# Cross attention and two local-attention layers: another order of VectorE's instructions in each step of the cross attention

## The chip, the cores and the metric

The kernel runs on one core of a Trainium2 chip. Its engines work side by side, each through its own instructions in order, and meet through semaphores: TensorE (PE in the profile; PEld are its weight loads), VectorE (DVE), ScalarE (ACT), GpSimd (POOL) and SyncE (SP), which here only issues DMAs. The metric is the device time of one execution in microseconds; the time before is the median of 3 runs.

## The reference

The input is 32 sequences of 128 tokens with 128 channels, x, and a context of the same shape. First comes a cross attention with 16 heads of 8 channels, added to x, then a normalisation and two layers (local attention with 8 heads of 64 channels and a window of 64, and a gated feed-forward), added again.

```python
def _layernorm(x, axis=-1, eps=1e-05):
    m = jnp.mean(x, axis=axis, keepdims=True)
    v = jnp.var(x, axis=axis, keepdims=True)
    return (x - m) / jnp.sqrt(v + eps)

# cross attention: query is the normalised x, key and value are the context
q = proj(query, Wq, bq)
k = proj(key, Wk, bk)
v = proj(value, Wv, bv)
q = q * cos + rotate_half(q) * sin
k = k * cos + rotate_half(k) * sin
attn = jnp.einsum('bhqd,bhkd->bhqk', q, k) * scale
attn_w = jax.nn.softmax(attn, axis=-1)
out = jnp.einsum('bhqk,bhkd->bhqd', attn_w, v)

x = x + _L0_xattn_ref(_layernorm(x, axis=-1), ctx_1024, ctx_1024, ...)
x = x + _L0_ffn_ref(_layernorm(x, axis=-1), ...)   # two layers
```

## The kernel before

One sequence is one tile of 128 tokens by 128 channels. The program is a software pipeline over steps t, written out in full, with one function per engine. The cross attention takes nine phases (X_STAT to X_Y, 0 to 8): in step t an engine does phase p of sequence t - p, so that up to nine sequences are in work at once. The helper `active(p)` is true where sequence t - p exists. The first layer begins at step 35, when the cross attention drains (steps 34 to 39); its steps, those of its feed-forward and of the second layer follow in the same loop. Nothing schedules: on each engine the order is that of the source, and each function waits by `wait_ge` for the semaphores that it needs.

In one step TensorE does, in this order: scores(0), project(1) for k, maxima_T, project_v, project_out, scores(1), project(0) for q, tokens_T, weigh. A scores group is 32 score products for half of the heads of one sequence, interleaved with the other half of the sequence two steps older, which is computed anew, transposed and less its row maxima. It waits for five semaphores (L359 to L375): q (x_q, from rotate_q on VectorE), k (x_k, from GpSimd), ScalarE's exponentials (x_exp), the transposed maxima (x_topc) and VectorE's row maxima (x_max), since the PSUM banks are shared. scores(0) needs both row maxima of the step before, scores(1) that of scores(0).

VectorE's part in a step: `maxima(half)` (L967) reduces 1024 scores a partition to 8 maxima; `rotate_q` (L975) multiplies the projected q, out of PSUM, by the rotation table and writes what the next step's scores(0) reads; `stats(0..2)` (L946, L949, L953) are mean and variance of a new sequence, `normalise` (L960) applies them one step later; `residual` (L995) adds project_out's result to x; `stats2(0..2)` (L1003, L1006, L1010) and `normalise_y` (L1016) are the same as stats and normalise for the normalisation ahead of the layers; `inv_sums` and `o_norm` (L982, L988) finish the weighted values after weigh, at the end of the step. In steps 14 to 16 `prepare` (L1047) follows: it splits the first layer's projection weights into a high and a low part (L1051, L1054) and scales the tables (L1059).

GpSimd in a step: rotate_k (L1289), add_bo (L1296), inv_std (L1283, needs stats(2)), split_maxima (L1306 to L1312, needs both maxima; maxima_T of the next step reads it), inv_std2 (L1319, needs stats2(2)). weigh on TensorE waits for the residual of its step.

Of the kernel before, what the change touches and what calls it, by code (L numbers as in the profile page):

```python
# [24 lines left out]
def after(signal, g, k=None):  # L25

    return (g + LEAD) * signal.per + (signal.per if k is None else k)
# [8 lines left out]
def build(nc, ins, out):  # L36
# [28 lines left out]
    X_STAT, X_IN, X_QK, X_S, X_TOP, X_ST, X_PV, X_OUT, X_Y = range(9)  # L65
# [22 lines left out]
    with ExitStack() as ctx:  # L88
# [137 lines left out]
        def bc(ap, shape):  # L226
            return ap.to_broadcast(shape)
# [16 lines left out]
        def chunk_of(g):  # L244
            return [lo <= g < hi for lo, hi in CHUNKS].index(True)
# [656 lines left out]
        def _(eng):  # L902
# [38 lines left out]
            def step_x(t, active):  # L941
                def stats(k):
                    b = t % 2
                    if k == 0:
                        eng.wait_ge(x_in[chunk_of(t)], 32)
                        eng.bn_stats(st[:, b, :], x_all[:, t, :]).then_inc(x_stat.sem, 1)  # L946
                    if k == 1:
                        eng.wait_ge(x_stat.sem, after(x_stat, t))
                        eng.bn_aggr(mv[:, b, :], st[:, b, :]).then_inc(x_mv.sem, 1)  # L949
                    if k == 2:  # L950
                        eng.wait_ge(x_mv.sem, after(x_mv, t))
                        eng.wait_ge(x_rstd.sem, after(x_rstd, t - 2))
                        eng.tensor_scalar(ve[:, b, :], mv[:, b, 1:2], EPS, None, ALU.add).then_inc(x_ve.sem, 1)  # L953

                def normalise():
                    s = t - X_IN
                    b = s % 2
                    eng.wait_ge(x_rstd.sem, after(x_rstd, s))
                    eng.wait_ge(x_tr.sem, after(x_tr, s - 2))
                    eng.tensor_scalar(xn[:, b, :], x_all[:, s, :], mv[:, b, 0:1],  # L960
                                      rstd[:, b, :], ALU.subtract, ALU.mult).then_inc(x_norm.sem, 1)

                def maxima(half):
                    s = t - X_S
                    eng.wait_ge(x_s.sem, after(x_s, s, half + 1))
                    eng.wait_ge(x_topp.sem, after(x_topp, s - 2))
                    eng.tensor_reduce(top[:, s % 2, 8 * half:8 * half + 8],  # L967
                                      ps[:, 2 * half:2 * half + 2, :].rearrange("p a (n k) -> p (a n) k", k=128),
                                      AX.X, ALU.max).then_inc(x_max.sem, 1)

                def rotate_q():
                    s = t - X_QK
                    eng.wait_ge(x_qp.sem, after(x_qp, s))
                    eng.wait_ge(x_st.sem, after(x_st, s - QKB))
                    eng.tensor_tensor(qT[:, s % QKB, :, :], ps[:, BQ, :].rearrange("p (n t) -> p n t", t=128),  # L975
                                      bc(tabx[:, 0:1, :], [128, SLABS, 128]), ALU.mult).then_inc(x_q.sem, 1)

                def inv_sums():
                    s = t - X_PV
                    eng.wait_ge(x_pv.sem, after(x_pv, s))  # L980
                    eng.wait_ge(x_o.sem, after(x_o, s - 1))
                    eng.reciprocal(rsx[:, :], ps[:, BO, 128:256]).then_inc(x_rsum.sem, 1)  # L982

                def o_norm():
                    s = t - X_PV
                    eng.wait_ge(x_rsum.sem, after(x_rsum, s))
                    eng.wait_ge(x_wo.sem, after(x_wo, s - 2))
                    eng.tensor_tensor(oT[:, (s % 2) * 128:(s % 2 + 1) * 128], ps[:, BO, 0:128], rsx[:, :],  # L988
                                      ALU.mult).then_inc(x_o.sem, 1)

                def residual():
                    s = t - X_OUT
                    eng.wait_ge(x_wo.sem, after(x_wo, s))
                    eng.wait_ge(x_bo.sem, after(x_bo, s))
                    eng.tensor_tensor(x_all[:, s, :], ps[:, BO, 256:384], x_all[:, s, :], ALU.add)\  # L995
                       .then_inc(x_res.sem, 1)

                def stats2(k):
                    s = t - X_OUT
                    b = s % 2  # L1000
                    if k == 0:
                        eng.wait_ge(x_res.sem, after(x_res, s))
                        eng.bn_stats(st2[:, b, :], x_all[:, s, :]).then_inc(x_stat2.sem, 1)  # L1003
                    if k == 1:
                        eng.wait_ge(x_stat2.sem, after(x_stat2, s))
                        eng.bn_aggr(mv2[:, b, :], st2[:, b, :]).then_inc(x_mv2.sem, 1)  # L1006
                    if k == 2:
                        eng.wait_ge(x_mv2.sem, after(x_mv2, s))
                        eng.wait_ge(x_rstd2.sem, after(x_rstd2, s - 2))
                        eng.tensor_scalar(ve2[:, b, :], mv2[:, b, 1:2], EPS, None, ALU.add).then_inc(x_ve2.sem, 1)  # L1010

                def normalise_y():
                    s = t - X_Y
                    b = s % 2
                    eng.wait_ge(x_rstd2.sem, after(x_rstd2, s))
                    eng.tensor_scalar(y_all[:, s, :], x_all[:, s, :],  # L1016
                                      mv2[:, b, 0:1], rstd2[:, b, :], ALU.subtract, ALU.mult).then_inc(y_in.sem, 1)

                if active(X_IN):
                    normalise()  # L1020
                if active(X_Y):
                    normalise_y()
                if active(X_STAT):
                    stats(0)
                if active(X_S):
                    maxima(0)
                if active(X_STAT):
                    stats(1)
                if active(X_OUT):
                    residual()  # L1030
                if active(X_STAT):
                    stats(2)
                if active(X_OUT):
                    stats2(0)
                if active(X_QK):
                    rotate_q()
                if active(X_OUT):
                    stats2(1)
                if active(X_S):
                    maxima(1)  # L1040
                if active(X_OUT):
                    stats2(2)
                if active(X_PV):
                    inv_sums()
                    o_norm()
# [212 lines left out]
            for t in range(END):  # L1258
                step_x(t, within(t))
                for layer in range(LAYERS):  # L1260
                    if PREP[layer] <= t < PREP[layer] + 3:
                        prepare(layer, t - PREP[layer])
                    step_l(layer, t - L_AT[layer])
                    step_f(layer, t - F_AT[layer])
# [188 lines left out]
```

## Time and profile before

| | |
|---|---|
| time, median of 3 runs | 1051.06 us (1049.92 to 1052.41) |
| the profiled execution | 1050.7 us |
| its span, first to last instruction | 1048.9 us |
| PE busy | 949.2 us (90%) |
| DVE busy | 866.1 us (83%) |
| ACT busy | 640.3 us (61%) |
| POOL busy | 568.9 us (54%) |

The cross attention takes about the first 290 us, some 8 us a step; the two layers take the rest. Busy shares are means over stages with different limits: in the cross attention PE is the busiest engine, in the local attention DVE is. An instruction's line number is that of the kernel before; in the changed kernel the numbers behind L1043 are one less.

### The profile page before, as it was taken

The numbers are of one execution on the slowest core, as the hardware profiler recorded it, in microseconds if no ns is written. First come the engines' busy times: TensorE is split into PE (matmuls) and PEld (weight loads), VectorE is DVE, ScalarE is ACT, GpSimd is POOL, SyncE is SP. The second block draws the span as 40 slices with busy tenths as digits, with TensorE's granted clock in tenths as the row PEclk, the third lists the DMA queues.
The fourth block names the chain that finished last, engine by engine and source line by source line (L and its number), as shares of the span: only waits on it lengthen the run. The fifth ranks groups of instructions, "written<-read, shape, count | busy, mean of one in ns | idle before, by whom it ended". The sixth has DMA issues, their size and how long they took to land.

```text
span 1048.9 us, 32639 instructions
## 1 busy us (share of the span) xinstructions
PE 949.2 (90%) x12268; PEld 838.3 (80%) x12390; DVE 866.1 (83%) x2021; ACT 640.3 (61%) x1291; POOL 568.9 (54%) x616
## 2 busy tenths in 40 slices
PE   4899899999978999999999899789999999998998
PEld 3788788888856777777777799767777777777998
DVE  3576766677669999999999677699999999997775
ACT  2344434434437777777777566477777777775664
POOL 2444434444346766666666343367766666664553
PEclk9999999999989999999999999999999999999999
DMA  7100000000000000000000000000000000000011
GB/s 214 44 3 2 18 23 3 3 3 3 2 1 2 2 2 2 2 2 2 2 2 2 12 2 2 21 1 2 2 2 2 2 2 2 2 2 1 22 32 32
DMA packets 17754, 12.60 MB, mean 12 GB/s; under 512 B 4884, under 2 KB 16064, under 8 KB 17600
## 3 DMA queue, kind: packets, MB, share of 16 engines
q1 hardware_dynamic: 17600, 10.50, 3.7%
q8 instruction: 102, 1.67, 0.7%
q14 instruction: 52, 0.43, 0.1%
HBM read 8.40 MB, written 2.10 MB: 10 GB/s over the span
## 4 chain that ended last, share of the span: by engine, by line
PE 36%; POOL 36%; issue 22%; DVE 3%; ACT 1%; SPq 1%; DMA 0%; POOLq 0%; DVEq 0%
POOL t L1345 19%; POOL rn L1354 17%; PE ps L656 7%; PE ps L397 6%; PE ps L446 5%; PE ps L343 5%; PE ps L671 4%; PE ps L352 3%; DVE top L967 1%; PE ps L633 1%; PE ps L641 1%; PE ps L416 1%; PE ps L422 1%; PE ps L596 0%; PE ps L560 0%
## 5 line engine op out<-in xcount | busy, mean ns | idle before, releaser
L1345 POOL TENSOR_TENSOR t<-raw,tab 128x512 f32<-128x512 f32 x128 | 195.2, 1546 | 100.0 <-ACT raw L798 90.0
L1354 POOL TENSOR_TENSOR rn<-ssc,nhalf 128x16 f32<-128x16 f32 x64 | 188.0, 2937 | 82.4 <-DVE ssc L1102 82.3
L710 ACT ACTIVATE probX<-ps 128x1024 f32<-128x1024 f32 x64 | 65.6, 1024 | 133.2 <-PE ps L352 133.2
L798 ACT ACTIVATE raw<-ps 128x1024 f32<-128x1024 f32 x64 | 65.6, 1025 | 116.2 <-PE ps L490 116.2
L488 PE MATMUL ps<-wr,hr 128*128 128x512 f32 x192 | 87.1, 454 | 40.0 <-issue 26.0
L656 PE MATMUL ps<-hTf,w 128*128 128x128 f32 (+1 forms) x768 | 98.6, 278 | 0.0
L1224 DVE SCALAR_TENSOR_TENSOR hid<-ps,b,gate 128x128 f32<-128x128 f32 (+1 forms) x192 | 58.6, 342 | 41.7 <-PE ps L656 38.9
L352 PE MATMUL ps<-qT,kT 32*128 32x128 f32 x1024 | 92.3, 297 | 0.0
L1375 POOL TENSOR_TENSOR rstd<-ve,nhalf 128x1 f32<-128x1 f32 x64 | 36.2, 566 | 100.7 <-DVE ve L1204 100.7
L656 PEld LDWEIGHTS ps<-hTf,w 128*128 128x128 f32 (+1 forms) x768 | 88.1, 179 | 0.0
L1128 DVE TENSOR_REDUCE top<-ps 128x4 f32<-128x512 f32 x128 | 82.0, 682 | 6.2 <-PE ps L547 6.2
L1084 DVE TENSOR_TENSOR t<-raw,tab 128x1024 f32<-128x1024 f32 x64 | 86.5, 1352 | 0.0
L343 PE MATMUL ps<-kT,qT 32*128 32x128 f32 x1024 | 74.7, 282 | 10.9 <-DVE top L967 8.1
L547 PEld LDWEIGHTS ps<-kT 64*128 64x128 f32 x1024 | 62.1, 187 | 27.1 <-issue 27.1
L975 DVE TENSOR_TENSOR qT<-ps,tabx 128x512 f32<-128x512 f32 x32 | 22.1, 692 | 74.1 <-PE ps L397 74.1
L572 PEld LDWEIGHTS ps<-vl,probX 128*64 128x64 f32 x2048 | 65.6, 139 | 21.9 <-issue 21.1
L1119 DVE TENSOR_TENSOR rot<-t,rn 128x1024 f32<-128x1024 f32 x64 | 79.6, 1244 | 3.4 <-issue 3.4
L343 PEld LDWEIGHTS ps<-kT,qT 32*128 32x128 f32 x1024 | 64.1, 187 | 22.6 <-issue 20.2
L1137 DVE TENSOR_TENSOR qT<-ps,top 128x512 f32<-128x512 f32 x128 | 81.8, 679 | 0.0
L488 PEld LDWEIGHTS ps<-wr,hr 128*128 128x128 f32 x192 | 37.0, 193 | 53.7 <-issue 34.0
L821 ACT ACTIVATE kT<-ps 128x1024 f32<-128x1024 f32 x64 | 65.8, 1028 | 23.0 <-PE ps L531 22.9
L829 ACT ACTIVATE qT<-qT 128x512 f32<-128x512 f32 x128 | 74.1, 633 | 9.0 <-DVE qT L1137 9.0
(134 smaller groups left out, 2735.5 us busy)
## 6 DMA issues: line engine op xcount, KB each, us to landing
out_dram<-x_all SPq DMA_DIRECT2D x8, 256.0 KB, 2.3
wqkv<-L_ffn_wqkv_dram SPq DMA_DIRECT2D x2, 768.0 KB, 6.8
w<-L_ffn_w_dram SPq DMA_DIRECT2D x2, 341.0 KB
x_all<-x_dram SPq DMA_DIRECT2D x1, 512.0 KB, 5.9
y_all<-ctx_dram SPq DMA_DIRECT2D x1, 512.0 KB, 7.3
wol<-L_ffn_wo_dram SPq DMA_DIRECT2D x2, 256.0 KB, 4.4
x_all<-x_dram SPq DMA_DIRECT2D x1, 256.0 KB, 3.4
y_all<-ctx_dram SPq DMA_DIRECT2D x1, 256.0 KB, 3.7
```

The costliest lines, as they stand in the source:

```text
L343: return eng.matmul(ps[:, j, n * 128:(n + 1) * 128], qT[r, b, n, :], kT[r, b, n, :], start=True, stop=True)
L352: return eng.matmul(ps[:, j, n * 128:(n + 1) * 128], kT[r, b, n, :], qT[r, b, n, :], start=False, stop=True)
L488: eng.matmul(dst, hr[:, b, 0, :], wr[:, 0, w], start=True, stop=False)
L656: mm = eng.matmul(ps[0:rows(j), FB_UP[b][half], j * 128:(j + 1) * 128], w1[:, lo:lo + rows(j)], hTf[:, b, :], start=True, stop=True)
L821: eng.activation(qkT[:, b, :], ps[:, LB_S:LB_S + 2, :].rearrange("p a b -> p (a b)"), ACT.Copy)\
L829: eng.activation(p, p, ACT.Exp, scale=SCALE_L).then_inc(l_exp.sem, 1)
L1084: eng.tensor_tensor(t1[:, b, :, :].rearrange("p a (h d) -> p a h d", d=DL), raw[:, b, :, :].rearrange("p a (h d) -> p a h d", d=DL), bc(ta ...
L1119: eng.tensor_tensor(rot[:, b, :].rearrange("p (h d) -> p h d", d=DL), t1[:, b, :, :].rearrange("p a (h d) -> p (a h) d", d=DL), bc(rn[:, b ...
L1128: eng.tensor_reduce(top[:, b, c * CH:(c + 1) * CH], ps[:, LB_S + c, :].rearrange("p (h k) -> p h k", k=128), AX.X, ALU.max)\
L1137: eng.tensor_tensor(prob[:, b, c * CH:(c + 1) * CH, :], ps[:, LB_S + c, :].rearrange("p (h k) -> p h k", k=128), bc(top[:, b, c * CH:(c + ...
L1345: eng.tensor_tensor(w[:, :, :, dst], r[:, :, :, src], bc(tab[:, 1:4:2, dst].unsqueeze(2), [128, 2, HL, H2]), ALU.mult)\
L1354: eng.tensor_tensor(rn[:, b, :], ssc[:, b, :], nhalf[:, :], ALU.pow).then_inc(l_rn.sem, 1)
```

## The change

Only the order in which VectorE's function calls the pieces of one cross-attention step is changed.

```diff
--- before.py
+++ after.py
@@ -1016,30 +1016,29 @@
                     eng.tensor_scalar(y_all[:, s, :], x_all[:, s, :],
                                       mv2[:, b, 0:1], rstd2[:, b, :], ALU.subtract, ALU.mult).then_inc(y_in.sem, 1)
 
+                if active(X_S):
+                    maxima(0)
                 if active(X_IN):
                     normalise()
+                if active(X_OUT):
+                    residual()
                 if active(X_Y):
                     normalise_y()
+                if active(X_OUT):
+                    stats2(0)
                 if active(X_STAT):
                     stats(0)
-                if active(X_S):
-                    maxima(0)
-                if active(X_STAT):
-                    stats(1)
-                if active(X_OUT):
-                    residual()
-                if active(X_STAT):
-                    stats(2)
-                if active(X_OUT):
-                    stats2(0)
-                if active(X_QK):
-                    rotate_q()
                 if active(X_OUT):
                     stats2(1)
                 if active(X_S):
                     maxima(1)
                 if active(X_OUT):
                     stats2(2)
+                if active(X_STAT):
+                    stats(1)
+                    stats(2)
+                if active(X_QK):
+                    rotate_q()
                 if active(X_PV):
                     inv_sums()
                     o_norm()
```

VectorE in a steady step before, from the first instruction behind o_norm to the last ahead of inv_sums (xn is the output of normalise, y_all of normalise_y, st and mv belong to stats, st2 and mv2 to stats2, top is a maximum, qT the rotated q):

```order
L960 TENSOR_SCALAR xn<-x_all,mv,rstd 128x128
L1016 TENSOR_SCALAR y_all<-x_all,mv2,rstd2 128x128
L946 BN_STATS st<-x_all 128x6
L967 TENSOR_REDUCE top<-ps 128x8
L949 BN_AGGR mv<-st 128x2
L995 TENSOR_TENSOR x_all<-ps,x_all 128x128
L953 TENSOR_SCALAR ve<-mv 128x1
L1003 BN_STATS st2<-x_all 128x6
L975 TENSOR_TENSOR qT<-ps,tabx 128x512
L1006 BN_AGGR mv2<-st2 128x2
L967 TENSOR_REDUCE top<-ps 128x8
L1010 TENSOR_SCALAR ve2<-mv2 128x1
```

And now:

```order
L967 TENSOR_REDUCE top<-ps 128x8
L960 TENSOR_SCALAR xn<-x_all,mv,rstd 128x128
L995 TENSOR_TENSOR x_all<-ps,x_all 128x128
L1016 TENSOR_SCALAR y_all<-x_all,mv2,rstd2 128x128
L1003 BN_STATS st2<-x_all 128x6
L946 BN_STATS st<-x_all 128x6
L1006 BN_AGGR mv2<-st2 128x2
L967 TENSOR_REDUCE top<-ps 128x8
L1010 TENSOR_SCALAR ve2<-mv2 128x1
L949 BN_AGGR mv<-st 128x2
L953 TENSOR_SCALAR ve<-mv 128x1
L975 TENSOR_TENSOR qT<-ps,tabx 128x512
```

The first maximum moved past normalise, normalise_y and stats(0) to the front; the second one stands ahead of rotate_q instead of behind it; rotate_q is last; normalise_y stands behind residual.

VectorE at the end of step 15 and the start of step 16, where the weight preparation (wr) stands between two steps, before:

```order
L1054 TENSOR_TENSOR wr<-wqkv,whi 128x1536
L960 TENSOR_SCALAR xn<-x_all,mv,rstd 128x128
L1016 TENSOR_SCALAR y_all<-x_all,mv2,rstd2 128x128
L946 BN_STATS st<-x_all 128x6
L967 TENSOR_REDUCE top<-ps 128x8
```

And now:

```order
L1053 TENSOR_TENSOR wr<-wqkv,whi 128x1536
L967 TENSOR_REDUCE top<-ps 128x8
L960 TENSOR_SCALAR xn<-x_all,mv,rstd 128x128
L995 TENSOR_TENSOR x_all<-ps,x_all 128x128
L1016 TENSOR_SCALAR y_all<-x_all,mv2,rstd2 128x128
```

The preparation stays where it was; what follows it first is the maximum.

## Rows read from the trace of the kernel before

**Rows 1.** TensorE to DMA by stretch (start:end length, busy us (instructions), granted clock), steady part.
```profile
200.00:250.00 50.00, 47.64 (x1015) 44.16 (x1029) 34.68 (x85) 20.81 (x37) 21.47 (x49) 1.00 0.01 3
```

**Rows 2.** Timeline, one steady step: start, duration, instruction, [idle before it].
```profile
201.48 1.19 DVE L967 TENSOR_REDUCE top<-ps 128x8 f32<-128x1024 f32 x1
...
202.79 0.18 PEld L343 LDWEIGHTS ps<-kT,qT 32*128 32x128 f32 x1 [0.21 <-issue]
...
204.12 0.34 DVE L960 TENSOR_SCALAR xn<-x_all,mv,rstd 128x128 f32<-128x128 f32 x1
...
204.37 0.34 DVE L1016 TENSOR_SCALAR y_all<-x_all,mv,rstd 128x128 f32<-128x128 f32 x1
...
204.83 1.21 DVE L967 TENSOR_REDUCE top<-ps 128x8 f32<-128x1024 f32 x1
...
205.61 0.30 PEld L422 LDWEIGHTS ps<-wx,oT 128*128 128x128 f32 x2
...
206.14 0.29 DVE L995 TENSOR_TENSOR x_all<-ps,x_all 128x128 f32<-128x128 f32 x1
206.15 0.22 PEld L343 LDWEIGHTS ps<-kT,qT 32*128 32x128 f32 x2 [0.24 <-issue]
...
206.26 1.27 POOL L1289 TENSOR_TENSOR kT<-kraw,tabx 128x512 f32<-128x512 f32 x1 [1.96 <-ACT kraw L718]
...
208.95 0.69 DVE L975 TENSOR_TENSOR qT<-ps,tabx 128x512 f32<-128x512 f32 x1 [2.19 <-PE ps L397]
...
210.95 0.22 PEld L343 LDWEIGHTS ps<-kT,qT 32*128 32x128 f32 x2 [0.21 <-issue]
```

**Rows 3.** Timeline, weight loads ahead of scores(1) in step 32.
```profile
262.78 0.30 PEld L422 LDWEIGHTS ps<-wx,oT 128*128 128x128 f32 x2
...
263.20 0.19 PEld L343 LDWEIGHTS ps<-kT,qT 32*128 32x128 f32 x2
```

**Rows 4.** Timeline, filling: steps 4 to 7, VectorE and weight loads.
```profile
32.25 0.69 DVE L975 TENSOR_TENSOR qT<-ps,tabx 128x512 f32<-128x512 f32 x1 [2.10 <-PE ps L397]
...
32.85 1.22 DVE L967 TENSOR_REDUCE top<-ps 128x8 f32<-128x1024 f32 x1
...
34.19 0.22 PEld L343 LDWEIGHTS ps<-kT,qT 32*128 32x128 f32 x2 [1.99 <-issue]
...
37.21 0.19 PEld L343 LDWEIGHTS ps<-kT,qT 32*128 32x128 f32 x2
...
41.91 0.22 PEld L343 LDWEIGHTS ps<-kT,qT 32*128 32x128 f32 x2 [2.00 <-issue]
...
51.28 0.19 PEld L343 LDWEIGHTS ps<-kT,qT 32*128 32x128 f32 x2 [0.20 <-issue]
```

**Rows 5.** Timeline, first loads of score groups in steps 15 to 17.
```profile
120.67 0.18 PEld L343 LDWEIGHTS ps<-kT,qT 32*128 32x128 f32 x1 [1.11 <-issue]
...
130.50 0.22 PEld L343 LDWEIGHTS ps<-kT,qT 32*128 32x128 f32 x2 [1.90 <-issue]
...
136.90 0.19 PEld L343 LDWEIGHTS ps<-kT,qT 32*128 32x128 f32 x2 [0.20 <-issue]
...
140.82 0.22 PEld L343 LDWEIGHTS ps<-kT,qT 32*128 32x128 f32 x2 [0.83 <-issue]
```

**Rows 6.** Timeline, draining: step 34, scores(1) and its row maxima.
```profile
279.14 0.22 PEld L343 LDWEIGHTS ps<-kT,qT 32*128 32x128 f32 x2 [1.13 <-issue]
...
280.44 1.23 DVE L967 TENSOR_REDUCE top<-ps 128x8 f32<-128x1024 f32 x1 [0.67 <-PE ps L343]
```

**Rows 7.** Busy time by stretch, two stretches with another granted clock.
```profile
43.70:47.00 3.30, 3.30 (x29) 3.01 (x32) 0.98 (x3) 1.88 (x4) 0.76 (x1) 0.50 0.00 0
132.40:135.70 3.30, 3.30 (x38) 2.88 (x41) 1.68 (x3) 1.11 (x2) 0.00 (x0) 0.50 0.02 5
```

**Rows 8.** Timeline, last layer: an addition on GpSimd, a normalisation on VectorE.
```profile
971.50 0.46 POOL L1380 TENSOR_TENSOR x_all<-x_all,y_all 128x128 f32<-128x128 f32 x1
971.57 0.47 DVE L1211 TENSOR_SCALAR xn<-ybf,mv,rstd 128x128 f32<-128x128 f32 x1 [0.46 <-POOL rstd L1375]
```

## The prediction

> **What bounds the kernel now.** The change touches the cross-attention stage alone, so I read that stage first, by its busy times: in its steady part TensorE is busy for 47.64 of 50 us at the full granted clock, VectorE for 34.68 [rows 1]. TensorE bounds the stage, and a gain can only come from what is idle on it. So the second view is the weight loads in order of time, which show an idle time more sharply than the overlapping matmuls. One step runs from the load at 202.79 to that at 210.95, 8.16 us, with scores(0) at the start and scores(1) at 206.15; I count positions in a step from 202.79 [rows 2]. Loads stand idle for 0.21 before scores(0) and for 0.24 before scores(1). Both begin 0.12 after a VectorE row maximum ends (201.48 + 1.19 = 202.67; 204.83 + 1.21 = 206.04), as a waiting engine does. How much of the two gaps is waiting? Step 32 tells: no statistics stand ahead of its maxima(0), and the load of scores(1) follows the last load before it (262.78 + 0.30) by 0.12 instead of 0.24 [rows 3]. Before scores(0), 0.20 remain even in step 7 and step 17 (51.28 and 136.90), where the idle time is the same though VectorE's work is arranged otherwise [rows 4, 5]. So the steady step waits for VectorE for 0.12 + 0.01, no more; the rest is the time of the five semaphore waits themselves.
>
> Larger waits lie outside the steady part: 1.99 and 2.00 while the pipeline fills [rows 4], 1.11, 1.90 and 0.83 in the three steps after VectorE's weight preparation [rows 5], 1.13 in step 34 while it drains [rows 6]. Behind two of them the granted clock is 0.50, so 1.2 GHz instead of 2.4: at 43.70 after the idle time that ended at 41.91, and at 132.40 after the one that ended at 130.50 [rows 7].
>
> **The change part by part.** No instruction is added or removed, and TensorE, ScalarE, GpSimd and SyncE keep their order; 12 of VectorE's 14 instructions in a step are permuted. The sum is made against the profiled execution, 1050.7 us (span 1048.9); the median of the runs is 1051.06, so nothing is to be corrected.
>
> *maxima(0) first.* It used to stand behind normalise, normalise_y and stats(0), which issue from 204.12 to 204.83: 0.71 [rows 2]. It now takes the place of normalise at 1.33. The scores are there by then, since a free VectorE starts 1.30 after the group's first load (280.44 against 279.14) [rows 6]. It ends at 2.54, and scores(1), which TensorE reaches at 3.24 (205.61 + 0.30 + 0.12), no longer waits: 0.12 a step.
>
> *maxima(1) ahead of rotate_q.* It starts 1.30 after scores(1), at 4.54, and ends by 5.75 instead of 8.05, so it cannot hold the next scores(0): 0.01 a step. Steps 8 to 14 and 18 to 31 are steady, 21 of them: 21 x 0.13 = 2.7.
>
> *What is late next.* Behind maxima(0) come normalise (to 2.79; its reader on TensorE stands behind project(0), whose product rotate_q reads at 6.16 [rows 2]) and residual. residual waits for project_out as before (206.14, position 3.35), and now normalise_y waits behind it, at 3.57. That is 0.1 after GpSimd starts its 1.27 us rotation of k at 206.26 [rows 2]. Beside a GpSimd multiply or add such an instruction does not run through: at 971.57 the same form took 0.47 and ended at 972.04, 0.08 after GpSimd's 971.50 + 0.46 [rows 8]. So I let normalise_y end at 4.82 and not at 3.91. stats2(0), stats(0) and stats2(1) follow to about 5.3, maxima(1) runs to 6.5, the three small statistics to 6.8, and rotate_q (0.69), whose input is ready at 3.24 + 2.80 = 6.04, ends at 7.4, against a need at 8.03. Without the hold it ends at 6.73. Either way it is hidden, by 0.6 or 1.3 us.
>
> The Trainium skill's page "SBUF — State Buffer", section "Who interferes with whom", says that VectorE's tensor_scalar, in its two-port mode, and GpSimd lock each other out, and that whichever is issued first runs to its end. Rows 8 agree. By that rule the change puts a VectorE instruction into a lock that it avoided before; the sum would be the same by it as without it, but the cover of rotate_q shrinks, which is the third rival below.
>
> *GpSimd.* Its inv_std now waits for stats(2), at about 6.8 instead of at 3.7, and behind it in its queue stand split_maxima (about 1.1) and inv_std2. They end near 9, and their readers come in the next step from position 10 on. The cost is nothing; it would be what GpSimd is late beyond 10.
>
> *The weight preparation (steps 15 to 17).* VectorE comes late by the preparation, which stays ahead of maxima(0). The waits beyond the fixed 0.12 are 0.99, 1.78 and 0.71 [rows 5]; each shrinks by the 0.71 of the three instructions that maxima(0) passes, to 0.28, 1.07 and nothing: 2.1.
>
> *The fill (steps 5 and 6).* rotate_q runs from 32.25, maxima(1) after it from 32.85 to 34.07, and then the load at 34.19 goes [rows 4]. In the new order rotate_q is last. Before step 5 it slides behind maxima(1): scores(1) starts at most 2.80 before 32.25, its maxima 1.30 later with 1.22 plus some 0.35 for two statistics, so rotate_q begins at 32.3 to 32.7 and ends near 33.3: 0.85 gained. Before step 6 it stays where it is and the 1.22 of the maxima behind it go, less an overlap of 0.08: 1.15. Together 2.0, between nothing and 3.6 (both waits down to 0.20).
>
> *The clock.* Steps 6 and most of 7 took 9.37 (41.91 to 51.28), where 3.02 (34.19 to 37.21) and 4.80 (206.15 to 210.95) are usual: 1.55 lost. After 130.50 the usual 4.80 took 6.40: 1.6 lost [rows 2, 4, 5]. Waits of 1.99 (to 34.19) and 1.11 (to 120.67) had no fall behind them, those of 2.00 and 1.90 had one. With 0.5 and 1.19 left I expect neither fall: 3.15.
>
> *The drain (step 34).* Of the 1.13, 1.01 is waiting for maxima(0). It starts earlier only until its scores are there, and ScalarE's exponentials end next: I take 0.4, half of what could go, and 0.2 for scores(0) of that step; bounds 0 and 1.2.
>
> *After the drain.* In steps 35 to 38 normalise_y stands behind a residual that waits, beside the first layer's work: at worst its own 0.34 in each, 1.4; I take nothing, since VectorE also waits there for the products of weigh. The layers themselves keep their order and start earlier.
>
> Sum: 2.7 + 2.1 + 2.0 + 3.15 + 0.6 = 10.55. 1050.7 - 10.55 gives **1040.1 us**.
>
> **The rivals.**
>
> *The clock still falls, or falls elsewhere.* For: 1.19 of idle time is left in step 16, more than the 1.11 that had no fall behind it, and the wait of 1.99 that had none shows that length alone does not decide. Against: every wait gets shorter. A fall costs 1.6, so one that stays gives 1041.7, two give 1043.3; a fall of the later stages that goes away by the shift gives 1038.5. The Trainium skill, "TensorE: Matmul & The Clock Gate", section "What's actually happening", says that the gate's window runs freely and isn't tied to the kernel's start. By it a shift of 10 us alone can move falls in the later stages either way; no row here tells which.
>
> *The steady gain is taken by the next wait.* Something else, ScalarE's first exponentials or the five waits themselves, may hold scores(1) in an ordinary step, and step 32 may be special, since no new tokens' statistics are taken there. Then 2.7 is missing: 1042.8. Against: the idle time there is 0.12 too when all five semaphores had come.
>
> *rotate_q becomes the bound (slower).* It is now VectorE's last instruction before scores(0) needs it. If GpSimd holds not one but several of VectorE's instructions at 3.6 to 5.2, rotate_q slides. One more hold by an addition of 0.46 [rows 8] moves it from 7.4 to 7.9, still covered; it decides from 8.0 on. At 8.5 each step would last 0.35 longer than before, in 25 steps 8.7, and the steady gain is gone: 1040.1 + 2.7 + 8.7 = 1051.5, slower. Against: the instructions behind normalise_y read one SBUF operand or PSUM, and the trace shows none of those held.
>
> **How the numbers follow.** Forecast as summed 0.66; clock 0.2; steady gain missing 0.09; rotate_q the bound 0.04; the rest 0.01. The range has 1.6 and another 1 below for a later fall that vanishes and a fuller gain in fill and drain, and reaches up to two remaining falls, or one beside a missing steady gain (1044.4): 1037.5 to 1044.6. About 0.2% (2 us) is what a measurement of this kernel can tell from no change; only the third rival and a sum of mishaps get there: faster 0.94, same 0.03, slower 0.03.
>
> **What would show it.** In the new profile the load of scores(1) follows the one before by 0.12 and the step is 8.02 to 8.04 long. normalise_y takes over 1 us beside GpSimd's rotation of k, and rotate_q ends about 0.6 before the next scores(0). The loads of steps 5 and 6 wait for rotate_q and no longer for a maximum; the waits of steps 15 to 17 are 0.4, 1.2 and 0.1. No granted clock of 0.50 stands between step 5 and step 18. I am wrong if loads of scores(0) start right behind rotate_q in steady steps, or if steps stay at 8.16 though maxima(0) ends early.

## The result and the profile after

The changed kernel takes 1038.99 us (median of six runs, 1038.23 to 1045.27) against 1050.96 us before (six runs): a ratio of 0.9896, 95% interval 0.9872 to 0.9920, so faster by about 12 us, or 1.0%. The profiled execution took 1039.04 us, with a span of 1037.3 us. Timed again beside other kernels it took 1040.13 us, a ratio of 0.9897 [0.9876, 0.9917].

In the steady part of the cross attention the profile counts TensorE's matmuls as busy throughout; before it was busy for 47.64 of these 50 us [rows 1]. The view and its columns are those of rows 1:

```profile
200.00:250.00 50.00, 50.00 (x1096) 44.90 (x1088) 40.97 (x87) 20.20 (x36) 22.93 (x54) 1.00 0.01 3
```

The two busy times do not compare to the last tenth: the ends of matmuls are modelled, the 50 us cut the steps at other places (hence 1015 and 1096 instructions), and each steady step of before has two matmuls fewer on record (167 against 169). The loads compare, 169 a step in both traces. One steady step of the changed kernel, to be read against rows 2 (start, duration, instruction, [idle time before it]):

```profile
201.27 0.19 PEld L343 LDWEIGHTS ps<-kT,qT 32*128 32x128 f32 x2 [0.20 <-issue]
...
202.61 1.21 DVE L967 TENSOR_REDUCE top<-ps 128x8 f32<-128x1024 f32 x1
203.74 0.34 DVE L960 TENSOR_SCALAR xn<-x_all,mv,rstd 128x128 f32<-128x128 f32 x1
204.06 0.30 PEld L422 LDWEIGHTS ps<-wx,oT 128*128 128x128 f32 x2
...
204.49 0.19 PEld L343 LDWEIGHTS ps<-kT,qT 32*128 32x128 f32 x2
204.60 0.29 DVE L995 TENSOR_TENSOR x_all<-ps,x_all 128x128 f32<-128x128 f32 x1 [0.52 <-PE ps L422]
204.72 1.26 POOL L1288 TENSOR_TENSOR kT<-kraw,tabx 128x512 f32<-128x512 f32 x1 [2.57 <-ACT kraw L718]
204.81 1.26 DVE L1016 TENSOR_SCALAR y_all<-x_all,mv,rstd 128x128 f32<-128x128 f32 x1
...
206.46 1.19 DVE L967 TENSOR_REDUCE top<-ps 128x8 f32<-128x1024 f32 x1
...
207.91 0.69 DVE L975 TENSOR_TENSOR qT<-ps,tabx 128x512 f32<-128x512 f32 x1
...
209.25 0.19 PEld L343 LDWEIGHTS ps<-kT,qT 32*128 32x128 f32 x2 [0.20 <-issue]
```

A step is 7.98 us long (209.25 - 201.27) instead of 8.16. maxima(0) ends at 203.82, and scores(1) begins at 204.49, 0.13 after the load before it (204.06 + 0.30): the wait is gone, and with it the second rival. maxima(1) ends 1.6 ahead of the next scores(0), rotate_q 0.65 ahead of it. normalise_y (L1016) takes 1.26 us instead of 0.34: it starts 0.09 behind GpSimd's rotation of k and ends 0.08 after it, as rows 8 had shown for another pair.

The fill and the preparation, against rows 4 and 5:

```profile
31.68 1.22 DVE L967 TENSOR_REDUCE top<-ps 128x8 f32<-128x1024 f32 x1 [0.67 <-PE ps L343]
...
33.10 0.69 DVE L975 TENSOR_TENSOR qT<-ps,tabx 128x512 f32<-128x512 f32 x1
...
33.85 0.19 PEld L343 LDWEIGHTS ps<-kT,qT 32*128 32x128 f32 x2 [1.03 <-DVE qT L975]
...
40.36 0.19 PEld L343 LDWEIGHTS ps<-kT,qT 32*128 32x128 f32 x2 [0.81 <-DVE qT L975]
...
48.12 0.19 PEld L343 LDWEIGHTS ps<-kT,qT 32*128 32x128 f32 x2 [0.20 <-issue]
...
115.50 0.22 PEld L343 LDWEIGHTS ps<-kT,qT 32*128 32x128 f32 x2 [0.44 <-issue]
...
124.63 0.22 PEld L343 LDWEIGHTS ps<-kT,qT 32*128 32x128 f32 x2 [1.24 <-issue]
...
129.43 0.19 PEld L343 LDWEIGHTS ps<-kT,qT 32*128 32x128 f32 x2 [0.20 <-issue]
```

rotate_q, not a maximum, now ends the waits of the fill, and they are 1.03 and 0.81 instead of 1.99 and 2.00. The waits behind the preparation are 0.44 and 1.24 instead of 1.11 and 1.90, and the one of step 17 is gone. The granted clock is 1.00 in both places of rows 7 (the stretches begin 1.8 and 1.9 behind the load that had waited, at 40.36 and 124.63, as there):

```profile
42.20:45.50 3.30, 3.30 (x58) 3.01 (x57) 1.99 (x4) 2.26 (x5) 1.67 (x2) 1.00 0.03 7
126.50:129.80 3.30, 3.30 (x89) 2.94 (x91) 1.82 (x6) 1.14 (x2) 1.84 (x6) 1.00 0.12 46
```

### The profile page after: what moved, and what is told of

It is laid out like the page before. It is cut to its first block, busy times and chain, and to the rows that moved or that the text cites. A ratio compares the mean times of both kernels' runs of the same rounds, so it can differ in the third digit from the quotient of the medians.

```text
span 1037.3 us, 32761 instructions
## 1 busy us (share of the span) xinstructions
PE 957.3 (92%) x12390; PEld 834.7 (80%) x12390; DVE 887.9 (86%) x2021; ACT 639.5 (62%) x1291; POOL 567.8 (55%) x616
## 4 chain that ended last, share of the span: by engine, by line
PE 37%; POOL 37%; issue 21%; DVE 3%; ACT 1%; SPq 1%; DMA 0%; POOLq 0%; DVEq 0%
POOL t L1344 19%; POOL rn L1353 18%; PE ps L656 7%; PE ps L397 5%; PE ps L446 5%; PE ps L352 4%; PE ps L343 4%; PE ps L671 4%; PE ps L394 2%; PE ps L633 1%; PE ps L641 1%; PE ps L416 1%; PE ps L422 1%; DVE top L967 0%; PE ps L596 0%
## 5 line engine op out<-in xcount | busy, mean ns | idle before, releaser
L1288 POOL TENSOR_TENSOR kT<-kraw,tabx 128x512 f32<-128x512 f32 x32 | 40.5, 1267 | 86.5 <-ACT kraw L718 86.5
L967 DVE TENSOR_REDUCE top<-ps 128x8 f32<-128x1024 f32 x64 | 77.2, 1206 | 10.1 <-PE ps L343 10.1
L1093 DVE TENSOR_REDUCE ss<-sq 128x16 f32<-128x1024 f32 x64 | 77.4, 1209 | 2.2 <-ACT sq L805 2.2
```

The costliest lines, as they stand in the source:

```text
L967: eng.tensor_reduce(top[:, s % 2, 8 * half:8 * half + 8], ps[:, 2 * half:2 * half + 2, :].rearrange("p a (n k) -> p (a n) k", k=128), AX.X ...
L1093: eng.tensor_reduce(ss[:, b, :], sq[:, :].rearrange("p (h d) -> p h d", d=DL), AX.X, ALU.add)\
```

## The experiments

From the first scores to step 35, where the layers begin, the kernel before took 260.78 us (21.72 to 282.51) and the changed one 248.69 (22.43 to 271.12). This stretch is compared below beside the medians; what follows it took 766.4 and 766.2 us.

**maxima(0) alone.** The order of before, with one move:

```diff
+                if active(X_S):
+                    maxima(0)
                 if active(X_IN):
                     normalise()
...
-                if active(X_S):
-                    maxima(0)
```

> The order of before with maxima(0) alone moved to the front of a step; rotate_q stays ahead of maxima(1). Theory (two independent parts): the waits of scores(1) go, so a steady step takes 8.02 us (8.16 before, 7.98 with the whole change), 21 steps x 0.14 = 3.0; the waits of steps 15 to 17 shrink by 2.1 and no granted clock of 0.5 follows them (1.6); 0.4 in the drain. The waits of 1.99 and 2.00 in the fill stay, and a granted clock of 0.5 behind them. Sum 7.1: 1043.9 us. Rival (all of the gain comes from maxima(0)): 1039.0. Rival (the gain comes from rotate_q's new place): 1051.

Measured: 1044.07 us, ratio 0.9944 [0.9928, 0.9959]. Loads and maxima of a steady step, and the fill:

```profile
42.70 0.22 PEld L343 LDWEIGHTS ps<-kT,qT 32*128 32x128 f32 x2 [2.00 <-issue]
...
45.73 0.19 PEld L343 LDWEIGHTS ps<-kT,qT 32*128 32x128 f32 x2
...
146.82 1.19 DVE L967 TENSOR_REDUCE top<-ps 128x8 f32<-128x1024 f32 x1
148.12 0.22 PEld L343 LDWEIGHTS ps<-kT,qT 32*128 32x128 f32 x2 [0.21 <-issue]
```
```profile
44.40:47.80 3.40, 3.23 (x55) 3.09 (x56) 1.62 (x5) 2.36 (x5) 1.62 (x2) 1.00 0.03 7
```

The waits of 2.00 in the fill stay and scores(0) still begins 0.11 behind maxima(1) (146.82 + 1.19). One thing did not come as expected: behind the wait that ended at 42.70 the clock did not fall (1.00 from 44.40 on; 45.73 - 42.70 = 3.03, the usual length). So the same wait had a fall behind it in one trace and none in the other. The stretch took 252.00 us, 8.8 less than before; 1.55 of that is the fall that was missing, and 7.2 the edit's own part, by the 7.1 expected.

**maxima(1) alone.** The order of before, with the other move:

```diff
+                if active(X_S):
+                    maxima(1)
                 if active(X_QK):
                     rotate_q()
                 if active(X_OUT):
                     stats2(1)
-                if active(X_S):
-                    maxima(1)
```

> The order of before with maxima(1) alone moved ahead of rotate_q. Theory: the fill gains its 3.6 (the waits ahead of steps 5 and 6 end with rotate_q, no granted clock of 0.5 behind them), a steady step 0.04 (x 21 = 0.8), the drain 0.2; the waits of 1.11, 1.90 and 0.83 in steps 15 to 17 stay and the granted clock falls behind 130 us as before. Sum 4.6: 1046.4 us, and the gains of this kernel and of the one with maxima(0) alone add up to that of the whole change. Rival (the gains overlap, since one wait hides the other): each alone reaches over 8 us, near 1041.

Measured: 1046.47 us, ratio 0.9963 [0.9949, 0.9978]; the stretch took 255.90 us, 4.9 less than before. The sums meet: 7.2 + 4.9 = 12.1, and the whole change saves 260.78 - 248.69 = 12.1. But the terms do not, and that the sums agree so closely is in part luck. The 0.04 of a steady step did not come: scores(0) no longer waits for maxima(1), yet scores(1) now waits the longer (0.28 instead of 0.24), and the step stays at 8.16 (207.57 - 199.41):

```profile
199.41 0.19 PEld L343 LDWEIGHTS ps<-kT,qT 32*128 32x128 f32 x2 [0.20 <-issue]
...
202.78 0.22 PEld L343 LDWEIGHTS ps<-kT,qT 32*128 32x128 f32 x2 [0.28 <-issue]
...
207.57 0.19 PEld L343 LDWEIGHTS ps<-kT,qT 32*128 32x128 f32 x2 [0.20 <-issue]
```

So in a steady step the parts are 0.15 and nothing, and the whole is 0.19: as long as scores(1) waits for maxima(0), an earlier scores(0) gains nothing. The fill made up for it: steps 3 to 6 took 4.3 less than before, where 3.6 were expected and the whole change gains 3.87 (with rotate_q directly behind maxima(1), not behind the last statistics, the wait ahead of step 5 is 0.80 instead of 1.03). By the medians the parts are 6.1 and 3.7, where the whole order with normalise_y moved, timed beside them, has 10.9; that fits within the spread of single runs. Its loads of step 5 and step 16, and the clock behind the latter:

```profile
33.67 0.19 PEld L343 LDWEIGHTS ps<-kT,qT 32*128 32x128 f32 x2 [0.80 <-DVE qT L975]
...
127.17 0.18 PEld L343 LDWEIGHTS ps<-kT,qT 32*128 32x128 f32 x1 [1.95 <-issue]
...
133.51 0.19 PEld L343 LDWEIGHTS ps<-kT,qT 32*128 32x128 f32 x2 [0.20 <-issue]
```
```profile
128.40:131.60 3.20, 2.87 (x17) 2.55 (x16) 1.55 (x2) 1.02 (x1) 0.84 (x4) 0.50 0.09 35
```

**normalise_y out of GpSimd's way.** The changed kernel, with normalise_y ahead of residual:

```diff
-                if active(X_OUT):
-                    residual()
                 if active(X_Y):
                     normalise_y()
+                if active(X_OUT):
+                    residual()
```

> The changed kernel with normalise_y ahead of residual again, so that it runs before GpSimd starts to rotate k. Theory (the hold is hidden): normalise_y takes 0.34 us instead of 1.26, rotate_q ends 1.3 us ahead of the next scores(0) instead of 0.65, a step stays at 7.98, and the time is that of the changed kernel, 1039.0 within 1. Rival (the hold costs on the path): a step gets shorter by what the hold costs, up to 0.9 x 25 = 22 us; already 0.05 a step would give 1037.7.

Measured: 1039.20 us, ratio 0.9898 [0.9880, 0.9915]: the same as the changed kernel. One step:

```profile
153.63 0.19 PEld L343 LDWEIGHTS ps<-kT,qT 32*128 32x128 f32 x2 [0.20 <-issue]
...
156.36 0.34 DVE L1016 TENSOR_SCALAR y_all<-x_all,mv,rstd 128x128 f32<-128x128 f32 x1
...
159.62 0.69 DVE L975 TENSOR_TENSOR qT<-ps,tabx 128x512 f32<-128x512 f32 x1
...
161.61 0.19 PEld L343 LDWEIGHTS ps<-kT,qT 32*128 32x128 f32 x2 [0.20 <-issue]
```

normalise_y is back at 0.34, rotate_q ends 1.3 ahead of scores(0), and the step stays at 7.98. The hold of 0.9 us in each steady step is real and costs nothing. It is what the Trainium skill's page "SBUF — State Buffer", section "Who interferes with whom", states of VectorE's tensor_scalar in a two-port mode beside GpSimd: whichever issues first holds the other back for its whole length. The times of both kernels agree (1.26 us behind GpSimd's start, 0.34 ahead of it); that the instruction runs in that mode no run here shows.

**rotate_q late.** The changed kernel with two reductions more ahead of rotate_q:

```diff
+        spare = sb("spare", [128, 2, 4])
...
+                if active(X_QK):
+                    for i in range(2):
+                        eng.tensor_reduce(spare[:, i, :], wx[:, :, :], AX.X, ALU.max)
                 if active(X_QK):
                     rotate_q()
```

> The changed kernel with two more reductions of 512 constants a partition (about 0.65 us each, by the reduction of 128x512 in the layers that takes 0.68) ahead of rotate_q; their results are not used. Theory (rotate_q is the next bound, with 0.65 of cover of which 0.05 is the signal): it ends 1.3 later, a steady step takes 0.7 longer, 8.7, scores(0) starts 0.05 behind rotate_q; 25 steps x 0.7 = 17, and 3 x 1.3 in the fill, where nothing covers it: 1039 + 21 = 1060 us. Rival (TensorE has other cover, such as its own queue): 8.0 a step and 1039 to 1043.

Measured: 1058.92 us, ratio 1.0084 [1.0062, 1.0106]: slower than before, and the stretch took 270.08 us, 21.4 more than in the changed kernel. Lines stand one higher here:

```profile
207.52 1.27 DVE L1043 TENSOR_REDUCE spare<-wx 128x4 f32<-128x512 f32 x2
...
208.71 0.68 DVE L976 TENSOR_TENSOR qT<-ps,tabx 128x512 f32<-128x512 f32 x1
...
209.45 0.19 PEld L344 LDWEIGHTS ps<-kT,qT 32*128 32x128 f32 x2 [0.77 <-DVE qT L976]
```
```profile
30.60:40.70 10.10, 8.72 (x76) 7.99 (x77) 5.82 (x12) 2.14 (x4) 3.01 (x7) 0.50 0.27 71
```

scores(0) now waits for rotate_q and starts 0.06 behind it; its load is idle for 0.77, 0.57 more than the fixed 0.20. rotate_q came 1.2 later, of which 0.6 was cover. That is the third rival's mechanism, and it decides where the prediction put it. The total came near the expected one partly by luck: a step takes 8.55, so 0.57 longer and not 0.7, while the fill (steps 3 to 6) lost 8.1 us instead of 3.9, beside a granted clock of 0.50 for 10 us, which was not expected.

**The waits of the preparation alone.** The changed kernel, but in steps 15 to 17 maxima(0) stands behind normalise, normalise_y and stats(0) (PREP[0] is 14):

```diff
-                if active(X_S):
+                if active(X_S) and not PREP[0] < t <= PREP[0] + 3:
                     maxima(0)
                 if active(X_IN):
                     normalise()
+                if PREP[0] < t <= PREP[0] + 3:
+                    normalise_y()
+                    stats(0)
+                    maxima(0)
...
-                if active(X_Y):
+                if active(X_Y) and not PREP[0] < t <= PREP[0] + 3:
                     normalise_y()
...
-                if active(X_STAT):
+                if active(X_STAT) and not PREP[0] < t <= PREP[0] + 3:
                     stats(0)
```

> The changed kernel, but in steps 15 to 17 alone maxima(0) stands behind normalise, normalise_y and stats(0) as before. Theory (these waits make the clock fall): waits of 1.1, 1.9 and 0.8 come back there, 2.1 in all, and behind the one of 1.9 the granted clock is 0.5 for some us, which costs 1.6: 1039.0 + 3.7 = 1042.7 us. Rival (the fall of before had another cause, or an accident of its moment): the waits alone come back, clock 1.0 throughout the steps: 1041.1.

Measured: 1042.97 us, ratio 0.9932 [0.9909, 0.9954], with a wide spread (1039.74 to 1048.00). Its interval overlaps with that of the changed kernel, so the times alone do not tell the two apart; the trace does. In the profiled run both came back, wait and clock:

```profile
124.96 0.22 PEld L343 LDWEIGHTS ps<-kT,qT 32*128 32x128 f32 x2 [1.95 <-issue]
...
131.35 0.19 PEld L343 LDWEIGHTS ps<-kT,qT 32*128 32x128 f32 x2 [0.20 <-issue]
```
```profile
125.30:128.50 3.20, 2.87 (x41) 2.83 (x39) 1.63 (x6) 0.81 (x1) 0.00 (x0) 0.50 0.33 138
282.30:292.30 10.00, 10.00 (x110) 8.11 (x113) 1.08 (x5) 4.16 (x5) 2.99 (x3) 0.50 0.01 2
```

131.35 - 124.96 = 6.39, as before the change (6.40), against 4.80. The stretch took 252.33 us, 3.6 more than in the changed kernel, by the 3.7 expected. That run, the longest of the six, was also long elsewhere: where the layers begin, at 282, the granted clock was 0.50 for over 10 us, and what follows step 35 took 772.5 us instead of 766.

**A version that goes on.** normalise_y ahead of residual, rotate_q directly behind maxima(1), and the first layer's preparation ahead of inv_sums, where VectorE idles for 0.79 in a steady step:

```diff
                 if active(X_S):
                     maxima(1)
+                if active(X_QK):
+                    rotate_q()
...
-                if active(X_QK):
-                    rotate_q()
+                if PREP[0] <= t < PREP[0] + 3:
+                    prepare(0, t - PREP[0])
                 if active(X_PV):
                     inv_sums()
...
-                    if PREP[layer] <= t < PREP[layer] + 3:
+                    if layer > 0 and PREP[layer] <= t < PREP[layer] + 3:
                         prepare(layer, t - PREP[layer])
```

> The changed kernel with normalise_y ahead of residual, rotate_q directly behind maxima(1) with the small statistics after it, and the weight preparation of the first layer ahead of inv_sums instead of behind o_norm, so that it fills VectorE's 0.79 of idle time there. Theory: the waits left at steps 15 and 16 (0.32 and 1.12 beyond the fixed 0.12) shrink by 0.3 and 0.8, and rotate_q, which ends the waits in the fill, comes 0.3 earlier in steps 4 to 6: 0.9. Sum 2.0: 1037.0 us. Rival (inv_sums behind the preparation delays weigh's readers): the wait moves to project_out or weigh in steps 15 and 16 and the time is that of the changed kernel, 1039.0, or up to 1 more.

Measured: 1038.22 us, ratio 0.9879 [0.9858, 0.9900]. The stretch took 246.62 us, 2.07 less than in the changed kernel, by the 2.0 expected, though in other parts: 1.5 in steps 15 to 17 (1.1 expected) and 0.4 in the fill (0.9 expected). But the layers behind it took 768.4. So it was run once more, beside the changed kernel:

> The changed kernel once more, on the chip and beside the runs on which the next one is timed: 1039.0 us, as before; no granted clock of 0.5 between step 5 and step 34.

> The kernel with rotate_q directly behind maxima(1) and the weight preparation ahead of inv_sums once more, beside the changed kernel on the same chip. In its first trace the cross attention up to step 35 was 2.07 us shorter than in the changed kernel (246.62 against 248.69 from the first scores), but the median only 0.8 lower. Theory (the 2 us are real, other falls of the clock later blur them): 1037.0 us, 2 below the changed kernel, within the spread of single runs. Rival (the layers take them back): the same time as the changed kernel, and the layers from step 35 on longer by 1 to 2.

Measured: 1040.13 us for the changed kernel and 1037.58 us for this one, ratio 0.9872 [0.9853, 0.9891]; the stretch took 248.60 and 246.63 us, the rest 766.3 and 765.8. The loads of scores(1) in steps 15 and 16, in its first trace:

```profile
113.92 0.19 PEld L343 LDWEIGHTS ps<-kT,qT 32*128 32x128 f32 x2
...
121.90 0.19 PEld L343 LDWEIGHTS ps<-kT,qT 32*128 32x128 f32 x2
```

They no longer wait beyond the fixed 0.12 (no idle time stands behind them). The 2 us are in both of its traces; its intervals overlap with those of the changed kernel, and both are clearly below before.

## Why the prediction was right

1040.1 us were forecast, 1038.99 measured; most of the difference lies in one term, the steady step. By the stretch of each part, from the first scores on:

| part | predicted | measured, from the loads |
|---|---|---|
| fill, steps 3 to 6, with the clock | 2.0 + 1.55 | 3.87 (29.56 to 25.69, up to step 7) |
| steady, 21 steps | 2.7 | 3.9 (21 x 0.187) |
| steps 15 to 17, with the clock | 2.1 + 1.6 | 3.7 (0.70 + 2.29 + 0.72) |
| steps 32 to 34 | 0.6 | 0.6 |
| after step 35 | 0 | 0.2 |

The first four add up to the 12.1 that the stretch lost. The first scores came 0.7 later in this execution; they lie between 21.3 and 22.7 us in all ten traces, so that is no part of the change.

- **The steady step** was the mis-sized term: 0.13 a step, measured 0.18 to 0.19. The two waits were read as idle time only. But a group of score loads that waited for a row maximum also runs 0.03 longer: 0.22 for a pair of loads in rows 2, 0.19 in the changed kernel. That happened twice a step, so 0.13 + 0.06 = 0.19, and in the kernel with maxima(0) alone once: it has the 0.22 at scores(0) and a step of 8.02.
- **The hold of normalise_y** came as worked out (1.26 us, rotate_q 0.65 ahead of the next scores(0) instead of 0.6), and the run without it shows that it is hidden.
- **rotate_q as next bound** was rightly placed: cover of 0.6, no loss until then.
- **The clock in the preparation** fell behind waits of 1.90 and 1.95 in three of three traces (before, maxima(1) alone, preparation late) and not behind those of 1.20 to 1.24 (the changed kernel, maxima(0) alone, normalise_y early). The Trainium skill, "TensorE: Matmul & The Clock Gate", section "What's actually happening", says that the gate follows how busy TensorE has been; these six traces agree.
- **The clock in the fill** was put down to the wait of 2.00 as a cause; that step was too strong. maxima(0) alone had that wait without a fall, so length alone does not decide, and that the 1.55 came in full is in part luck: the medians of before may hold them in some executions only, which no run shows. The 9.37 us from 41.91 to 51.28, which the prediction calls steps 6 and most of 7, are step 6 alone; the sum made with them is right.
- **A clock that falls elsewhere**, the first rival's other half, is not seen in this trace: from step 35 on the granted clock falls three times before (at 299.6, 323.5 and 678.5 us) and three times now (at 288.0, 311.9 and 666.9), besides the last 2 us of each, and that part took 766.4 and 766.2 us.
- **The drain** came to the estimated 0.6. The wait ahead of step 34's scores(1) shrank by 0.26 and not 0.4, that ahead of its scores(0) by the 0.2 estimated. The load of scores(1) starts 0.31 behind maxima(0) now, so VectorE no longer ends that wait. In seven of the other traces it starts 0.18 behind ScalarE's exponentials (here 0.28), which the prediction took to end next. The load of scores(0) before, then the rows of the changed kernel:

```profile
276.00 0.22 PEld L343 LDWEIGHTS ps<-kT,qT 32*128 32x128 f32 x2 [0.43 <-issue]
```
```profile
264.89 0.19 PEld L343 LDWEIGHTS ps<-kT,qT 32*128 32x128 f32 x2 [0.20 <-issue]
...
266.23 1.21 DVE L967 TENSOR_REDUCE top<-ps 128x8 f32<-128x1024 f32 x1
266.46 1.02 ACT L710 ACTIVATE probX<-ps 128x1024 f32<-128x1024 f32 x1 [3.52 <-PE ps L352]
267.76 0.22 PEld L343 LDWEIGHTS ps<-kT,qT 32*128 32x128 f32 x2 [0.87 <-issue]
```

Open is the one execution of 1045.27 us; no trace of it exists. In the late-preparation run the layers took 6 us longer beside a longer low clock where they begin, but no run changed that clock alone, and nothing shows that it was so there.

## What to carry to other kernels

Where one engine bounds a pipeline, order the helper engine's instructions by when the bound engine asks for their results, and put what is read a step later into the gaps. Before believing an idle time, find a step in which the suspected wait cannot occur: what stays there is the price of the semaphores (here 0.12 and 0.20), and of the idle time only the rest can be won. A wait that goes gains nothing while another in the same step still holds: maxima(1) alone freed scores(0), and the steady step stayed as it was, since scores(1) still waited. Look at the fill, the drain and the odd steps too: here ten of them gave two thirds of the gain, about 3.1 us of it because two of their waits had a fall of the clock behind them. And compare an expectation term by term: three of the sums here agreed while their terms did not.

## What the runs showed of the hardware

A group of score loads that waited for a row maximum of VectorE ran 0.03 us longer (0.22 instead of 0.19 for a pair of loads), in both waits of before and in the one that is left with maxima(0) alone; one that waited for rotate_q did not (0.19 behind waits of 1.03 and 0.81 in the changed kernel). Why is not shown. A tensor_scalar of only 128 columns was held for the whole of a GpSimd multiplication, 0.34 us becoming 1.26, where the profile of before shows no such hold in this stage. In the cross attention of all ten traces nine waits of score loads lasted 1.90 us or more. The granted clock fell behind six of them: 2.00 and 1.90 before, 1.95 with maxima(1) alone, 1.95 with the late preparation, 2.19 and 1.90 with the late rotate_q. It did not fall behind the 1.99 before nor behind the 1.99 and 2.00 with maxima(0) alone, and it fell behind none of 1.24 or less.
